# A graph network's second edge pass: an fp16 cast moved to GpSimd, its consumers three steps later

### Which function is being tuned?

```python
kv_in = jnp.concatenate([h[src], edge_feat], axis=-1)
k = _mlp(kv_in, hk_W1, hk_b1, hk_g, hk_be, hk_W2, hk_b2).reshape(-1, NH, HEAD)
v = _mlp(kv_in, hv_W1, hv_b1, hv_g, hv_be, hv_W2, hv_b2).reshape(-1, NH, HEAD)
...
ex = jnp.exp(logits - mx[dst])
den = jax.ops.segment_sum(ex, dst, num_segments=N)
alpha = ex / den[dst]
m = alpha[..., None] * v
out = jax.ops.segment_sum(m, dst, num_segments=N).reshape(N, OUT)
```

### What does the change do?

The first fp16 part of the weighted values is cast by GpSimd, between its gather and its scatter. VectorE's comparison and its subtraction for the second part act on chunk c-8 in place of c-5, TensorE's sums on c-9 in place of c-6, ScalarE's copy on c-10 in place of c-7, and GpSimd's scatter on c-14 in place of c-11. The weighted values, their two parts and S have four buffers each, where there were one, two and two. The loads on SyncE are as they were.

```diff
-LAG = 11
+LAG = 14
+HIGH = 8
 LATE = 5
...
-            wv = sb("ewv", [P, D])
-            wp = sb("ewp", [P, 2, 2, D], F16)
+            wv = sb("ewv", [P, 4, D])
+            wp = sb("ewp", [P, 4, 2, D], F16)
             dr = sb("edr", [P, UN, P], I32)
-            S = sb("eS", [P, 2, P], F16)
+            S = sb("eS", [P, 4, P], F16)
...
+                    if V and 0 <= c - HIGH < CH:
+                        x = c - HIGH
+                        g.wait_ge(f["wv"], x + 1)
+                        if x >= 4:
+                            g.wait_ge(f["tot_ps"], x - 3)
+                        g.tensor_copy(wp[:, x % 4, 0, :], wv[:, x % 4, :]).then_inc(f["wv_hi"], 1)
...
-                    if not (isinstance(c, int) and c < 1):
-                        dve.wait_ge(f["wv_lo"], c)
+                    if not (isinstance(c, int) and c < 4):
+                        dve.wait_ge(f["wv_lo"], c - 3)
...
-                    if not (isinstance(c, int) and c < 2):
-                        dve.wait_ge(f["tot_ps"], c - 1)
+                    if not (isinstance(c, int) and c < 4):
+                        dve.wait_ge(f["tot_ps"], c - 3)
...
-                def wv_high(j, u):
-                    c = UN * j + u
-                    dve.wait_ge(f["wv"], c + 1)
-                    dve.tensor_copy(wp[:, u % 2, 0, :], wv[:, :]).then_inc(f["wv_hi"], 1)
...
-                    if V and (not static or 0 <= c - 5 < CH):
-                        compare(*at(j, u, -5))
+                    if V and (not static or 0 <= c - 8 < CH):
+                        compare(*at(j, u, -8))
                     if not static or 0 <= c - 1 < CH:
                         normalise(*at(j, u, -1))
-                    if V and (not static or 0 <= c - 5 < CH):
-                        wv_high(*at(j, u, -5))
                     if not static or 0 <= c - 3 < CH:
                         r_low(*at(j, u, -3))
-                    if not static or 0 <= c - 5 < CH:
-                        (wv_low if V else sum_heads)(*at(j, u, -5))
-                chunks(dve, step, CH + 5)
+                    if V and (not static or 0 <= c - 8 < CH):
+                        wv_low(*at(j, u, -8))
+                    if not V and (not static or 0 <= c - 5 < CH):
+                        sum_heads(*at(j, u, -5))
+                chunks(dve, step, CH + 8)
...
-                    if V and (not static or 0 <= c - 7 < CH):
-                        total(*at(j, u, -7))
+                    if V and (not static or 0 <= c - 10 < CH):
+                        total(*at(j, u, -10))
...
-                    if V and (not static or 0 <= c - 6 < CH):
-                        total(*at(j, u, -6))
-                chunks(pe, step, CH + 5)
+                    if V and (not static or 0 <= c - 9 < CH):
+                        total(*at(j, u, -9))
+                chunks(pe, step, CH + 8)
```

More of the change, by code:

```diff
@@ L1522, in weigh @@
                     dve.wait_ge(f["y"], b + c + 1)
-                    if not (isinstance(c, int) and c < 1):
-                        dve.wait_ge(f["wv_lo"], c)
-                    dve.scalar_tensor_tensor(wv[:, :].rearrange("p (h d) -> p h d", h=NH),
+                    if not (isinstance(c, int) and c < 4):
+                        dve.wait_ge(f["wv_lo"], c - 3)
+                    dve.scalar_tensor_tensor(wv[:, u % 4, :].rearrange("p (h d) -> p h d", h=NH),
                                              py[u % 2][0:P, :].rearrange("p (h d) -> p h d", h=NH), 1.0 / UP,
@@ L1533, in compare @@
                     dve.wait_ge(d_in[u], loaded(j, u, False))
-                    if not (isinstance(c, int) and c < 2):
-                        dve.wait_ge(f["tot_ps"], c - 1)
-                    dve.tensor_scalar(S[:, u % 2, :], dr[:, u, :], env.dstf[:, bass.ds(c, 1)], None, ALU.is_equal).then_inc(f["sz"], 1)
-                def wv_high(j, u):
-                    c = UN * j + u
-                    dve.wait_ge(f["wv"], c + 1)
-                    dve.tensor_copy(wp[:, u % 2, 0, :], wv[:, :]).then_inc(f["wv_hi"], 1)
+                    if not (isinstance(c, int) and c < 4):
+                        dve.wait_ge(f["tot_ps"], c - 3)
+                    dve.tensor_scalar(S[:, u % 4, :], dr[:, u, :], env.dstf[:, bass.ds(c, 1)], None, ALU.is_equal).then_inc(f["sz"], 1)
                 def wv_low(j, u):
@@ L1546, in wv_low @@
                     dve.wait_ge(f["wv_hi"], c + 1)
-                    dve.tensor_tensor(wp[:, u % 2, 1, :], wv[:, :], wp[:, u % 2, 0, :], ALU.subtract).then_inc(f["wv_lo"], 1)
+                    dve.tensor_tensor(wp[:, u % 4, 1, :], wv[:, u % 4, :], wp[:, u % 4, 0, :], ALU.subtract).then_inc(f["wv_lo"], 1)
                 dve.memset(eps[:, :], EPS * UP2 * UP2).then_inc(f["eps"], 1)
@@ L1630, in step @@
                         r_high(*at(j, u, -2))
-                chunks(act, step, CH + 6)
+                chunks(act, step, CH + 9)
             @block.tensor
@@ L1670, in total @@
                     for part in range(2):
-                        pe.matmul(po[0:P, :], S[:, u % 2, :], wp[:, u % 2, part, :], start=(part == 0), stop=(part == 1))
+                        pe.matmul(po[0:P, :], S[:, u % 4, :], wp[:, u % 4, part, :], start=(part == 0), stop=(part == 1))
                     for part in range(2):
-                        last = pe.matmul(pd[0:P, 0:NH], S[:, u % 2, :], env.LP[:, part, bass.ds(c * NH, NH)],
+                        last = pe.matmul(pd[0:P, 0:NH], S[:, u % 4, :], env.LP[:, part, bass.ds(c * NH, NH)],
                                          start=(part == 0), stop=(part == 1))
```

### What does the profiler show before the change?

One profiled execution on the slowest core, in us unless ns is written; L12 is line 12 of the kernel. 1 busy time (PEld: TensorE's weight loads), 2 busy tenths in 40 slices (PEclk: granted clock), 3 DMA queues, 4 the chain that ended last, 5 costly groups with the idle time before them and its releaser, 6 DMA issues. The chain is left out here.

```text
span 2722.8 us, 39477 instructions
## 1 busy us (share of the span) xinstructions
PE 2478.7 (91%) x10692; PEld 1541.0 (57%) x10692; DVE 1863.3 (68%) x4304; ACT 1377.1 (51%) x3812; POOL 1106.8 (41%) x877
## 2 busy tenths in 40 slices
PE   5999899999799999999944999999999989959869
PEld 3564348644366666666623666666666646534453
DVE  5573744342589899898977999999999933323582
ACT  1110311101188888888834888888888820001310
POOL 6777310000066666666602666666666510000000
PEclk9998998899799999999966999999999999869888
DMA  7000122021165555555523454444444420020001
GB/s 235 2 2 2 47 52 73 0 86 36 51 162 161 160 161 160 161 160 160 155 39 87 113 111 100 96 96 95 96 96 96 86 63 1 1 75 1 0 1 38
DMA packets 270078, 225.75 MB, mean 83 GB/s; under 512 B 170161, under 2 KB 213935, under 8 KB 269924
## 3 DMA queue, kind: packets, MB, share of 16 engines
q0 software_dynamic: 157760, 135.99, 19.5%
q1 hardware_dynamic: 110181, 82.47, 12.7%
q10 hardware_dynamic: 2063, 6.40, 0.8%
HBM read 203.59 MB, written 62.09 MB: 98 GB/s over the span
## 5 line engine op out<-in xcount | busy, mean ns | idle before, releaser
L1660 PE MATMUL pey<-W2Ek,erT 128*125 128x512 f16 x2040 | 468.6, 379 | 0.0
L1660 PE MATMUL pey<-W2Ev,erT 128*125 128x512 f16 x2040 | 468.4, 379 | 0.0
L1446 POOL DMA_INDIRECT hg<-hidden_k,srci x170 | 221.6, 1304 | 438.4 <-POOLq L1258 384.6
L1660 PEld LDWEIGHTS pey<-W2Ek,erT 128*125 128x125 f16 x2040 | 272.9, 136 | 136.5 <-issue 0.4
L1660 PEld LDWEIGHTS pey<-W2Ev,erT 128*125 128x125 f16 x2040 | 272.3, 136 | 136.1 <-DVE erT L1486 0.2
L1446 POOL DMA_INDIRECT hg<-hidden_v,srci x170 | 207.9, 1223 | 320.5 <-DVE ehs L1475 224.7
L1475 DVE TENSOR_TENSOR ehs<-peh,hg 125x512 f32<-125x512 f32 x340 | 235.1, 692 | 100.5 <-PE peh L1642 87.3
L1589 ACT ACTIVATE esq<-ehs 125x512 f32<-125x512 f32 x340 | 214.2, 630 | 139.2 <-DVE ehs L1475 139.2
L1453 POOL DMA_INDIRECT eqg<-queries,dsti x170 | 206.0, 1212 | 148.3 <-DVE logits L1518 147.1
L1459 POOL DMA_INDIRECT aggregate<-etot,scati x170 | 231.3, 1361 | 69.4 <-issue 49.3
L1600 ACT ACTIVATE er<-pet,edge_bek,edge_gk 128x125 f32<-128x125 f32 x680 | 250.8, 447 | 0.6 <-PE pet L1650 0.6
(11 more groups left out here) (385 smaller groups left out, 4170.0 us busy)
## 6 DMA issues: line engine op xcount, KB each, us to landing
ef<-in_edge_attr SPq DMA_DIRECT2D x340, 64.0 KB, 4.6
edr<-in_dst SPq DMA_DIRECT2D x170, 61.0 KB
counts<-shared ACTq DMA_DIRECT2D x1, 3750.0 KB, 13.0
aggregate<-shared SPq DMA_DIRECT2D x1, 2937.0 KB, 21.0
shared<-counts SPq DMA_DIRECT2D x10, 273.4 KB
counts<-cnum,cidx POOLq DMA_INDIRECT x170, 2.6
hg<-hidden_k,srci POOLq DMA_INDIRECT x170, 5.6
eqg<-queries,dsti POOLq DMA_INDIRECT x170, 5.4
```

Source lines behind the costliest of these rows:

```text
L1446: g.indirect_dma_start(out=hg[:, u, :], out_offset=None, in_=tab[mode][:, :], in_offset=bass.IndirectOffsetOnAxis(ap=env.srci[:, c:c + 1], ...
L1660: last = pe.matmul(py[u % 2][0:P, :], rT[:, u, r, sl(k)], W2[:, w2, k, :], start=(k == 0 and r == w2), stop=(k == KC - 1 and r == 1))
```

### How fast was the old version?

| what | value |
|---|---|
| time, median of 3 runs | 2720.42 us (2720.1 to 2723.14) |
| the profiled execution's own time | 2724.45 us |
| its span | 2722.8 us |
| TensorE matmuls busy | 2478.7 us (91%) |
| VectorE busy | 1863.3 us (68%) |
| ScalarE busy | 1377.1 us (51%) |
| GpSimd busy | 1106.8 us (41%) |
| VectorE cast `ewp<-ewv` (L1542), 170 times | first at 1490.8, last at 2196.5 us |

### What was expected?

The prediction took a closed loop in the second edge pass as the bound: 1.8 us plus a 4.9 us landing, 6.7 us a step. Some 160 lengthened steps add about 420 us, drain a few: 3140 us, range 3000 to 3310.

### What happened to the run time?

New time over old: 1.0711, so slower.

The changed kernel takes 2914.82 us (2911.74 to 2920.27) beside 2721.28 us for the kernel before (medians of four executions each): a ratio of 1.0711, 95% interval 1.0699 to 1.0724. The profiled execution took 2911.74 us; its span is 2909.8 us, 187.0 us more than that of the execution profiled before.

The account below looks back on a forecast made before the run.

Parts of the forecast that it names:

- TensorE set the pace, so taking the cast off VectorE buys nothing: Second edge pass: TensorE's matmuls make about 4.2 us a step, so the 0.4 us taken off VectorE buys nothing.
- A cast of up to 1.6 us fits into GpSimd's step: Second edge pass: GpSimd, busy 2.6 us a step, has room for the cast beside its gather and scatter.
- The loop from a comparison through the issue and landing of the features, ScalarE's cast and VectorE's subtraction to the next comparison, 1.8 us and the landing: Second edge pass: the later comparison releases features the next step needs; 1.8 us and the landing make 6.7 us a step.
- The landing of the features, estimated at 4.9 us on the ground that longer steps load the DMA engines less: Edge-feature loads, second pass: landing falls from a 5.8 us median to 4.9 us as longer steps load DMA engines less.
- the 160 steps that were foretold: Second edge pass: some 160 steps lengthen by 2.5 to 2.7 us each, about 420 us.
- Three more steps of drain add a few us: End of the second edge pass: three more steps of drain add a few us.
- The strongest way to not slower, a landing within 2.4 us that leaves TensorE the limit: Second edge pass: features land within 2.4 us once queues are quiet, giving 2722 us; within 0.2% had chance 0.04.

### Why the direction was right and the size wrong

**The main cause.** In the second pass SyncE's one queue holds each load of edge features behind a load of destinations, and that one waits for VectorE's comparison to free a buffer. The change moved the comparison three steps later and left the loads where they were. So the comparison of one step released the features that the next step needed, and every step contained a whole DMA landing: 5.25 us in place of 4.18, times 169 is 181 us of the 187 us by which the span grew. The kernel before with nothing changed but its destination loads, issued three steps earlier so that the same loop closes, took 2924.94 us; the changed kernel with its destination loads moved three steps later, which opens the loop, took 2730.32 us.

**TensorE set the pace, so taking the cast off VectorE buys nothing: right.** With the destination loads of the changed kernel moved three steps later too, VectorE was busy for 17.7 us less in 140 than before (130.62 to 112.94), TensorE for all 140, and the kernel was 7.6 us slower than before.

**A cast of up to 1.6 us fits into GpSimd's step: right in effect.** The cast took 0.61 us as median, up to 2.12. With the loop opened as above GpSimd was busy for 110.90 of 140 us, the cast included, and TensorE did not wait. With the cast put back on VectorE the changed kernel took 2917.22 us, the same within 0.1%.

**The loop from a comparison through the issue and landing of the features, ScalarE's cast and VectorE's subtraction to the next comparison, 1.8 us and the landing: right.** Averaged over the loads from 1700 to 2150 us, the comparison's end to the features' issue takes 0.35 us, their issue to ScalarE's cast 3.43, that to the subtraction's start 0.34, that to the end of the next comparison 0.93 + 0.28: together 5.33 us, the step in that stretch. The part without the landing is 1.90.

**The landing of the features, estimated at 4.9 us on the ground that longer steps load the DMA engines less: wrong, and this is the step that failed.** It was 3.4 us as median and 3.43 as mean up to ScalarE's cast, so 1.47 us less; over the 160 steps that were foretold this is 235 us, and the forecast of 3140 us was 225 us above the 2914.82 measured. The sum had smaller slips beside it: 6.7 less 4.2 us over 160 steps is 400 us and not 420, a landing of 5.8 us gives about 3270 us and not 3310, and the pass has 169 steps.

The reason given does not hold either. Throughput did fall, from 96 to 76 GB/s, but the landing is as short without that. In the kernel before, GpSimd issued a gather 1.1 us ahead of the features, and they landed in 5.8 us. With that gather issued 0.5 us behind them, and GpSimd's scatter 2.6 us behind in place of 0.46, the kernel before still ran in 2721.82 us and moved 97 GB/s, yet the features landed in 3.1 us. In the changed kernel the gather comes 2.7 us behind the features as mean, and they land in 3.4. How gather and scatter share the effect is open. The trace before held the warning: in its first pass, from 900 to 1300 us at 160 GB/s, the same load landed in 3.7 us as median:

```profile
DMA to landing us min/median/max: 2.7/3.7/5.1
```

So the mean load alone could not be what made 5.8 us at 96 GB/s.

**Three more steps of drain add a few us: right, 8 us.** From the last weighing to the next stage it is 19.5 us in place of 11.4; with the loop closed in the kernel before and no step moved it stayed at 11.3.

**The strongest way to not slower, a landing within 2.4 us that leaves TensorE the limit: it did not come.** The shortest landing from 1800 to 2100 us was 2.6 us, and the median 3.4.

### What carries over to other kernels?

When a consumer is moved later in a software pipeline, follow its release as well as its input: whoever refills its buffer waits longer, and in an in-order queue of loads everything behind that refill waits too. Move the refill by as many steps as the consumer: here that one number was worth 184.5 us (2914.82 to 2730.32). A queue of its own or a deeper ring for the refill may do as well; neither was run. And a landing time read from a trace belongs to what was issued around it: before it goes into the sum of a new schedule, look where the gathers and scatters will stand in that schedule.

### What did the runs show of the hardware?

GpSimd's cast and VectorE's normalisation hinder one another, and in nearly all steps the one that starts first is not the one that waits. Three pairs from the changed kernel's timeline, the last two with the VectorE subtraction that follows:

```profile
1807.34 0.61 POOL L1462 CAST ewp<-ewv 125x512 f16<-125x512 f32 x1 [0.94 <-DVE ewv L1533]
1807.39 0.85 DVE L1505 TENSOR_SCALAR exh<-ehs,ers 125x512 f32<-125x512 f32 x1
...
1817.53 0.48 DVE L1505 TENSOR_SCALAR exh<-ehs,ers 125x512 f32<-125x512 f32 x1
1817.55 2.12 POOL L1462 CAST ewp<-ewv 125x512 f16<-125x512 f32 x1 [0.92 <-DVE ewv L1533]
...
1817.93 0.67 DVE L1493 TENSOR_TENSOR erT<-er,erT 128x500 f16<-128x500 f32 x1
...
1844.50 0.48 DVE L1505 TENSOR_SCALAR exh<-ehs,ers 125x512 f32<-125x512 f32 x1
1844.57 0.88 POOL L1462 CAST ewp<-ewv 125x512 f16<-125x512 f32 x1 [0.93 <-PE ped L1675]
1844.90 1.08 DVE L1493 TENSOR_TENSOR erT<-er,erT 128x500 f16<-128x500 f32 x1
```

With the cast 0.05 us ahead, as in 93 of the 170 steps, the normalisation takes 0.85 us and the cast 0.61. With the normalisation 0.02 or 0.07 us ahead it takes 0.48 us, and the cast 2.12 or 0.88. The Trainium skill, "SBUF — State Buffer", section "Who interferes with whom", says that VectorE's two-port forms, which `tensor_scalar` can take, and GpSimd share a pair of ports, and that issue order decides who blocks. The pairs agree with that: the normalisation loses 0.37 us where it comes second and nothing where it comes first. The cast's 2.12 us is not the normalisation's doing alone: the subtraction behind it kept its 0.67 us there, while in the pair with the short cast it was the subtraction that took longer, 1.08 us. None of these losses shows in the time: with the cast back on VectorE the changed kernel took 2917.22 us in place of 2914.82.
